# A transposed inverse made by a turn and a ScalarE copy, and a deviation by ScalarE's square root

## The edit

The transposed inverse of a level is no longer a product and a predicated copy: TensorE transposes the inverse that VectorE has just completed, and ScalarE copies all of it. Its places in the order are later. In the first norm, ScalarE takes the square root of variance plus epsilon and VectorE its reciprocal, where VectorE added epsilon and GpSimd raised to the power of -0.5. The second norm still takes GpSimd's power.

```diff
@@ -86,9 +86,9 @@
 AT = dict(proj0a=8, proj0b=28, silu0=37, sq0=43, sum0=50, proj1a=10, proj1b=48, silu1=57, sq1=66, sum1=99, proj2a=65,
           proj2b=79, silu2=97, sq2=102, sum2=104, proj3a=91, proj3b=103, silu3=106, sq3=109, sum3=110, seed=111,
           newt0=112, newt1=114, newt2=119, norm=120, vb=180, kb=125, kt=126, kbt=129, eye=139, eyet=96, kt_c=127,
-          kbt_c=131, dot=187, at=135, aa=136, nat=143, cp0=146, cpt0=161, z1=154, zc1=157, inv1=164, invt1=168, cp1=167,
-          cpt1=171, z2=172, zc2=175, inv2=176, invt2=177, cp2=181, cpt2=183, z3=185, zc3=190, inv3=194, invt3=203,
-          cp3=200, cpt3=206, z4=204, zc4=214, inv4=215, invt4=220, cp4=216, cpt4=231, z5=221, zc5=230, inv5=233, cp5=235,
+          kbt_c=131, dot=187, at=135, aa=136, nat=143, cp0=146, cpt0=161, z1=154, zc1=157, inv1=164, invt1=173, cp1=167,
+          cpt1=176, z2=172, zc2=175, inv2=176, invt2=186, cp2=181, cpt2=191, z3=185, zc3=190, inv3=194, invt3=205,
+          cp3=200, cpt3=215, z4=204, zc4=214, inv4=215, invt4=222, cp4=216, cpt4=231, z5=221, zc5=230, inv5=233, cp5=235,
           xk=239, g=245, p1=250, p2=252, cs=261, scan=263, spread=266, ts=267, y1=268, t1=275, osd=279, tr=278, u=285,
           o=287, osq=289, rms=292, rnewt0=293, rnewt1=294, rnewt2=296, on=301, to=305, to_c=307, res=295, wo=310,
           mom=314, rstd=315, shift=319, x1=323, x1t=324, x1t_c=331, logits=334, tanh=342, sc=367, r0=343, r1=344, r2=350,
@@ -130,7 +130,8 @@
         shared_gu, shared_down = sb("shared_gu", [P, 2 * NS * I]), sb("shared_down", [P, NS, D])
         tri_b, ones_b = sb("tri_b", [P, P], BF16), sb("ones_b", [P, P], BF16)
         share = sb("share", [P, P])
-        minus_half, half = sb("minus_half", [P, NT]), sb("half", [P, 1])
+        deviation = [sb(f"deviation{n}", [P, NT]) for n in range(2)]
+        minus_half, half, eps = sb("minus_half", [P, NT]), sb("half", [P, 1]), sb("eps", [P, 1])
         zero = sb("zero", [P, RW])
 
         xc = [sb(f"xc{n}", [P, KS + L]) for n in range(2)]
@@ -401,8 +402,8 @@
 
         @block.gpsimd
         def _(pool):
-            def inverse_std(b, tiles=NT):
-                pool.wait_ge(S.ve_done, b + 1)
+            def inverse_std(b, tiles):
+                pool.wait_ge(S.ve_done, b - B + 1)
                 pool.tensor_tensor(rstd[b % 2][:, 0:tiles], var_eps[b % 2][:, 0:tiles], minus_half[:, 0:tiles],
                                    ALU.pow).then_inc(S.rstd_done, 1)
 
@@ -416,15 +417,12 @@
                                         rows[:, NT * a + i, :], None).then_inc(scat[a], 16)
 
             pool.memset(minus_half[:, :], -0.5)
+            pool.memset(eps[:, :], LN_EPS)
             pool.memset(half[:, :], 0.5).then_inc(S.half_set, 1)
             pool.wait_ge(S.places_in, 16)
             pool.wait_ge(S.half_set, 1)
-            for _, a, n in sorted([(a * CYCLE + AT["rstd"], a, -1) for a in range(B)]
-                                  + [(a * CYCLE + at, a, n) for a in range(B) for n, at in enumerate(SPREAD)]):
-                if n < 0:
-                    inverse_std(a)
-                else:
-                    scatter(a, n)
+            for _, a, n in sorted((a * CYCLE + at, a, n) for a in range(B) for n, at in enumerate(SPREAD)):
+                scatter(a, n)
 
             for q in range(QUADS):
                 pool.wait_ge(S.go_done, q + 1)
@@ -490,9 +488,10 @@
                 for k in range(1, LEVELS):
                     if op == f"zc{k}":
                         act.wait_ge(S.z_mm, (LEVELS - 1) * a + k)
-                        if k >= 2:
-                            act.wait_ge(S.invt_mm, (LEVELS - 2) * a + k - 1)
                         act.activation(z_sb, fb[:, :], ACT.Copy).then_inc(S.z_done, 1)
+                    if op == f"cpt{k}":
+                        act.wait_ge(S.invt_mm, (LEVELS - 2) * a + k)
+                        act.activation(inv_t[n], fa[:, :], ACT.Copy).then_inc(S.invt_done, 1)
                 if op == "spread":
                     act.wait_ge(S.state_done, a + 1)
                     if a >= 1:
@@ -507,6 +506,9 @@
                     if a >= 1:
                         act.wait_ge(S.wo_mm, a)
                     act.activation(on_chan, ba[:, :], ACT.Copy).then_inc(S.ont_done, 1)
+                if op == "rstd":
+                    act.wait_ge(S.mv_done, a + 1)
+                    act.activation(deviation[n][:, :], mean_var[n][:, :, 1], ACT.Sqrt, bias=eps[:, 0:1]).then_inc(S.dev_done, 1)
                 if op == "x1":
                     act.wait_ge(S.nmr_done, a + 1)
                     for i in range(NT):
@@ -629,10 +631,15 @@
                 for i in range(tiles):
                     ins = dve.bn_aggr(mean_var[n][:, i, :], stats[:, i, :])
                 ins.then_inc(S.mv_done, 1)
+                if b < B:
+                    return
                 dve.wait_ge(S.mv_done, b + 1)
                 dve.tensor_scalar(var_eps[n][:, 0:tiles], mean_var[n][:, 0:tiles, 1], LN_EPS, None, ALU.add).then_inc(S.ve_done, 1)
 
             def shifted(b, tiles=NT):
+                if b < B:
+                    dve.wait_ge(S.dev_done, b + 1)
+                    dve.reciprocal(rstd[b % 2][:, :], deviation[b % 2][:, :]).then_inc(S.rstd_done, 1)
                 dve.wait_ge(S.rstd_done, b + 1)
                 dve.scalar_tensor_tensor(out=shift[b % 2][:, 0:tiles], in0=mean_var[b % 2][:, 0:tiles, 0], scalar=-1.0,
                                          in1=rstd[b % 2][:, 0:tiles], op0=ALU.mult, op1=ALU.mult).then_inc(S.nmr_done, 1)
@@ -689,10 +696,6 @@
                         dve.wait_ge(S.inv_mm, (LEVELS - 1) * a + k)
                         dve.wait_ge(S.inv_done, LEVELS * a + k)
                         dve.copy_predicated(by_tile(inv), mask_of(k, 0), by_tile(fc[:, :])).then_inc(S.inv_done, 1)
-                    if op == f"cpt{k}":
-                        dve.wait_ge(S.invt_mm, (LEVELS - 2) * a + k)
-                        dve.wait_ge(S.invt_done, (LEVELS - 1) * a + k)
-                        dve.copy_predicated(by_tile(inv_t[n]), mask_of(k, 1), by_tile(fa[:, :])).then_inc(S.invt_done, 1)
                 if op == "g":
                     dve.wait_ge(S.xk_mm, a + 1)
                     dve.scalar_tensor_tensor(out=g_sb, in0=by_tile(fb[:, :]), scalar=1.5, in1=qkv[n][:, :, D:2 * D],
@@ -1141,7 +1144,9 @@
                         pe.wait_ge(S.invt_done, (LEVELS - 1) * a + k)
                         tiles(fc, lambda i: blk(inv_t[n], i), lambda i: blk(z_sb, i)).then_inc(S.inv_mm, 1)
                     if op == f"invt{k}":
-                        tiles(fa, lambda i: blk(z_sb, i), lambda i: blk(inv_t[n], i)).then_inc(S.invt_mm, 1)
+
+                        pe.wait_ge(S.inv_done, LEVELS * a + k + 1)
+                        turned(fa, lambda i: blk(inv, i)).then_inc(S.invt_mm, 1)
                 if op == "xk":
                     pe.wait_ge(S.inv_done, LEVELS * (a + 1))
                     tiles(fb, lambda i: blk(inv, i), lambda i: qkv[n][:, i, D:2 * D]).then_inc(S.xk_mm, 1)
```

More of the change, by code:

```diff
@@ L230, in block_program @@
             sx_done sd_mm ksd_done osd_done y_done tr_mm u_done o_done osq_done t_done orms_done orr_done on_done
-            ont_mm ont_done res_mm wo_mm st_done mv_done ve_done rstd_done nmr_done x1_done x1t_mm x1t_done
+            ont_mm ont_done res_mm wo_mm st_done mv_done ve_done dev_done rstd_done nmr_done x1_done x1t_mm x1t_done
             logit_mm route_step tanh_done score_done
@@ L235, in block_program @@
             x1s_mm x1s_done sg_mm su_mm ss2_done m_done shy_mm base_done
-            col_mm col_done ntl_done cum_mm cut_done rest_mm pad_done ge_done wide_done e_mm
+            col_mm col_done ntl_done cum_mm cut_done rest_mm pad_done wide_done e_mm
             row_done wcol_done id_done zero_pad
```

## What the kernel has to compute

```python
A = einsum('bnihd,bnjhd->bnij', Kb, K)            # chunks of 64 tokens
T0 = eye(C) - tril(A, -1)
def body(i, T):                                   # rows one after another: T becomes (1 + tril(A, -1))^-1
    row = T[:, :, i]; acc = einsum('bnj,bnjc->bnc', row, T)
    ...
W, U = T @ Kb, T @ Vb
...                                               # diagonal state over the chunks, head RMS norm
x = layernorm(x + attention(x))                   # the first norm
# 64 experts, 8 per token, plus a shared expert
x = layernorm(x + routed(x) + shared(x))          # the second norm
```

## Baseline

| what | value |
|---|---|
| median of three runs | 879.55 us |
| the profiled execution's own time | 879.09 us |
| its span | 877.3 us |
| PE busy | 720.6 us (82%) |
| DVE busy | 501.1 us (57%) |
| ACT busy | 310.1 us (35%) |
| POOL busy | 546.5 us (62%) |
| stretch 212 to 256 us: PE, DVE, ACT, POOL busy | 38.77, 36.91, 14.22, 33.40 us |
| stretch 256 to 300 us: PE, DVE, ACT, POOL busy | 38.80, 36.77, 14.15, 33.07 us |

### Its profile

The page is one execution under the profiler, slowest core; times in us unless marked ns, Lnnn a source line. Parts: engine busy times, 40 slices in busy tenths (PEclk is TensorE's granted clock), DMA queues, the critical chain, the costliest instruction groups (busy, mean ns, idle before and its releaser), DMA issues.

```text
span 877.3 us, 17276 instructions
## 1 busy us (share of the span) xinstructions
PE 720.6 (82%) x5084; PEld 622.5 (71%) x5084; DVE 501.1 (57%) x1688; ACT 310.1 (35%) x835; POOL 546.5 (62%) x558
## 2 busy tenths in 40 slices
PE   5789898989797978686899899898898978961395
PEld 3577686768585857543559899798888978961385
DVE  2367979797979796757437534434443343330285
ACT  2223232424242423121136564644554546330032
POOL 0000277777777776767744777777777777777251
PEclk9799999989899998777699888988998998895599
DMA  7202041414141413112326444444434434311695
GB/s 197 77 1 89 15 142 61 146 61 146 57 146 57 135 58 98 61 51 83 100 71 153 126 122 117 109 111 116 113 102 121 112 102 110 109 40 52 257 408 215
DMA packets 89951, 97.48 MB, mean 111 GB/s; under 512 B 21837, under 2 KB 73781, under 8 KB 89860
## 3 DMA queue, kind: packets, MB, share of 16 engines
q1 hardware_dynamic: 66659, 58.29, 23.4%
q0 software_dynamic: 20992, 36.74, 12.4%
q10 hardware_dynamic: 2208, 1.35, 0.5%
HBM read 55.02 MB, written 42.34 MB: 111 GB/s over the span
## 4 chain that ended last, share of the span: by engine, by line
POOL 26%; PE 23%; issue 21%; DVE 18%; DMA 9%; ACT 1%; SPq 1%; POOLq 1%; ACTq 0%; DVEq 0%
POOL y_dram L434 16%; POOL rows_dram L415 9%; DMA y_dram<-arena 4%; DMA arena<-y_dram 3%; PE fc L1082 3%; PE pb L1107 2%; PE fa L1082 2%; PE pa L1107 2%; PE ba L1087 2%; PE fb L1082 2%; DVE arena L691 1%; PE bb L1082 1%; DVE arena L1030 1%; DVE arena L695 1%; PE pb L1087 1%
## 5 line engine op out<-in xcount | busy, mean ns | idle before, releaser
L434 POOL DMA_INDIRECT y_dram<-arena x272 | 266.3, 979 | 100.0 <-issue 77.1
L415 POOL DMA_INDIRECT rows_dram<-rows x256 | 254.8, 995 | 98.9 <-issue 77.3
L406 POOL TENSOR_TENSOR rstd<-var_eps,minus_half 128x2 f32<-128x2 f32 (+1 forms) x24 | 25.1, 1046 | 125.8 <-DVE var_eps L633 125.8
L590 ACT ACTIVATE arena<-weights 128x176 f32 x384 | 99.0, 336 | 0.7 <-issue 0.3
L1030 DVE TENSOR_TENSOR arena<-bb,arena 128x512 f32<-128x512 f32 x34 | 23.5, 692 | 93.3 <-DMA y_dram<-arena 85.2
L1030 DVE TENSOR_TENSOR arena<-ba,arena 128x512 f32<-128x512 f32 x34 | 23.5, 692 | 90.8 <-DMA y_dram<-arena 87.5
L1082 PEld LDWEIGHTS fb<-arena 128*128 128x128 f32 x384 | 47.2, 191 | 20.6 <-issue 11.3
L1082 PE MATMUL fb<-arena 128*128 128x128 f32 x384 | 52.8, 280 | 10.9 <-DVE arena L691 10.6
L1302 PE MATMUL ba<-weights,arena 88*128 x304 | 43.4, 293 | 21.0 <-DVE arena L1055 20.9
L1302 PE MATMUL bb<-weights,arena 88*128 x336 | 50.0, 302 | 11.9 <-DVE arena L1055 11.7
L495 ACT ACTIVATE arena<-fb 128x512 f32<-128x512 f32 x40 | 23.9, 597 | 100.2 <-PE fb L1082 100.2
(11 more groups left out here) (276 smaller groups left out, 1490.7 us busy)
## 6 DMA issues: line engine op xcount, KB each, us to landing
arena<-y_dram SPq DMA_DIRECT2D x16, 1024.0 KB, 12.0
arena<-rows_dram SPq DMA_DIRECT2D x192, 76.0 KB
weights<-experts SPq DMA_DIRECT2D x16, 608.0 KB, 6.4
arena<-rows_dram SPq DMA_DIRECT2D x128, 38.0 KB
y_dram<-arena POOLq DMA_INDIRECT x272
rows_dram<-rows POOLq DMA_INDIRECT x256, 2.3
xc<-x_chan SPq DMA_DIRECT2D x8, 256.0 KB, 3.7
x_res<-x_tok SPq DMA_DIRECT2D x8, 256.0 KB, 3.0
```

Of the source, the lines that this page charges most:

```text
L406: pool.tensor_tensor(rstd[b % 2][:, 0:tiles], var_eps[b % 2][:, 0:tiles], minus_half[:, 0:tiles], ALU.pow).then_inc(S.rstd_done, 1)
L415: pool.indirect_dma_start(rows_dram, bass.IndirectOffsetOnAxis(ap=slot_of(a)[:, i, k:k + 1], axis=0), rows[:, NT * a + i, :], None).then_i ...
L434: pool.indirect_dma_start(y_dram, bass.IndirectOffsetOnAxis(ap=go_to[:, t:t + 1], axis=0), y_sb[q % YRING][:, i, :], None, bounds_check=B ...
L590: ins = act.activation(w_here[q % 2][:, (parts(q) * i + h) * 2 * I:(parts(q) * i + h + 1) * 2 * I], weights[:, bass.ds(at[i], 2 * I)], ACT ...
```

## Forecast, written ahead of the run

VectorE and TensorE, with few gaps, were taken to bound periods of about 44 us; 2 us delay less 1.2 us saved adds 0.6 to 0.8 us each, about 5 us in all: 884 us, range 873 to 892 us.

## On the chip

The kernel now needs 0.67% more time.

The changed kernel takes 885.32 us (882.48 to 887.32), beside 879.03 us (877.58 to 883.56) for the kernel before on the same chips: a ratio of 1.0067, with a 95% interval of 1.0048 to 1.0085. It is slower by about 6 us. The profiled execution took 884.7 us, with a span of 882.9 us, 5.6 us longer than before's.

A forecast was written before the change was run, and what follows sets the result against it.

The forecast's parts named there:

- Two loads per sequence, for the square root and back.: ScalarE, first norm: the square root needs another table than SiLU and tanh, so two table loads per sequence, 1.28 us each.
- The first load stands behind the wait for the moments: ScalarE ahead of the square root: if so placed, statistics-to-shift takes about 0.6 us longer and the queued level copy is held up.
- The second load delays the tanh: ScalarE after x1, ahead of SiLU, the copy of x1 transposed and the tanh: tanh and routing start come 2 us later.
- the 1.2 us saved on VectorE behind it: VectorE behind the routing's start: two of the four removed predicated copies per sequence lie there, saving 1.2 us.
- a period grows by 0.6 to 0.8 us: Each sequence's period of about 44 us: 2 us delay less 1.2 us saved; about 5 us over seven or eight periods.
- The latency of the levels mostly hides behind the projections.: Inverse levels, now by transpose and ScalarE copy: their added latency is mostly covered by the projections; no size given.
- The scatters' tail gains nothing: GpSimd's scatters at the kernel's end: no gain, since the last routing comes later as well.
- The way to the other side: First load in ScalarE's idle time, tanh only 0.7 us later, periods 0.5 us or more shorter: about 875 us; faster 0.36.

## Review

### Why the prediction named the right time for the wrong reason

The number was right by luck. The main cause of the loss: ScalarE's square root needs another table than SiLU and tanh, and in the last two of eight sequences, where no next sequence runs beside, the switches stand in the chain that leads to the last scatters. With the norm of those two sequences alone put back to GpSimd's power, the kernel took 876.94 us, a ratio to before of 0.9992 (0.9976 to 1.0008), where the whole change had 885.32 us and 1.0067. More than half of the loss is not the loads' own time: with every load kept and seven unread matmuls added where the last inverse waits beside the seventh sequence's routing, the kernel took 879.75 us (ratio 1.0019). In the traces that part is TensorE's clock, which fell to half in the changed kernel (0.50 from 355 to 360 us) and stayed full with the added matmuls.

- **Two loads per sequence, for the square root and back.** Right, at 1.28 us each, in the first six sequences and in the eighth. The seventh has three: the one ahead of the tanh brought a table without SiLU, so the shared expert's SiLU needed another at 381.33 us.
- **The first load stands behind the wait for the moments, and makes the way from the statistics to the shift 0.6 us longer.** Wrong in seven of the eight sequences. In the sixth it ran 2.8 us ahead of the square root, in ScalarE's idle time, and moments to shift became 0.78 us shorter (1.03 against 1.81 us). Only the square root waits for the moments; the load of its table does not. In the eighth it did come behind the moments, since a copy stood ahead of it.
- **The second load delays the tanh, and the routing's first step with it, by 2 us.** Mis-sized: from the moments to the routing's first step it is 0.46 us more (7.04 against 6.58 us).
- **Less the 1.2 us saved on VectorE behind it, a period grows by 0.6 to 0.8 us, five us in all.** This is the step that failed: a period got shorter, 43.10 us in the mean of five against 43.58 us before. The delay of 2 us was 0.46 us. But the sum itself does not come out either. With 0.46 us less 1.2 us a period should lose 0.74 us, and it lost 0.48 us; in four other traces of the same six sequences it lost 0.10 to 0.37 us. With the norm changed alone, and nothing saved on VectorE, the first step came 0.24 us later, yet the mean period was 44.23 us, 0.64 us longer, and that kernel took 885.66 us. With the inverse changed alone the first step came 0.26 us later and the mean period was 0.2 us shorter, not 0.9. So the two halves of the change do not simply add up, and what sets a period stays open.
- **The latency of the levels mostly hides behind the projections.** Right for the last sequence, even without projections beside it: going back to the product there, beside the powers of the last two norms, changed nothing (876.87 us against 876.94 us). In the first sequence about 1 us shows: its moments stand at 81.00 us in the changed kernel and at 81.39 us with the inverse changed alone, against 80.09 us before and 80.07 us with the norm changed alone.
- **The scatters' tail gains nothing, as the last routing comes later too.** Right in that, and it is where the loss arose: the eighth sequence's scatters began 3.7 us later, though GpSimd had got rid of its powers. What I left out is that the last two sequences are not periods like the others. The seventh has no SiLU to take the load back, so it fell between the logits and the tanh; TensorE then waited 2.72 us and went on at the granted clock of 0.50 (1.2 GHz), with 2.05 us for what had taken 1.13, and VectorE waited 2.03 us for one of these products while the routing queued behind. The eighth has the shared expert's copy and SiLU around its square root, and pays for two loads in line, 1.74 us more from moments to x1 and about 2.1 us to the routing's count.

The way to the other side that I had named, a first load in idle time and a kernel of about 875 us, is what happened in the first six sequences, if with a smaller gain than the 0.5 us or more that I had given it; the forecast of 884 us was met by a loss that it did not contain. The Trainium skill ("TensorE: Matmul & The Clock Gate", section "HAM oscillation — how this bites in real kernels") tells of a kernel whose waits between bursts of matmuls throw TensorE's clock back. The changed kernel's trace agrees in that the clock fell during the wait of 2.72 us; but with the eighth norm alone by GpSimd's power the same wait left the clock full, so the wait alone does not decide it.

### What to carry to other kernels

Read the first and the last turns of a software pipeline by themselves: what hides behind the neighbour in the middle stands in the chain at the end, and an operation can take one form in the middle and another in the last turns. Before an activation function is added, look for what stands behind the load back: here with one that fell ahead of SiLU the routing's first step came 0.46 us later, and with one directly ahead of a tanh that everything waited for the chain grew by most of a table load, and TensorE's clock fell. A fall of the clock costs where another engine waits for the products: from 355 to 360 us VectorE lost 2.03 us to it in the changed kernel, and hardly anything with the last two norms by power, where the clock fell too (0.67) but two products later. Where small products wait in a chain, work that nobody reads can pay (879.75 us against 885.32 us).

### What the runs showed of the hardware that I had not expected

- A table load of ScalarE can run ahead of its activation's wait: in the changed kernel it started at 294.08 us and the square root, 1.54 us after the load's end, at 296.90.
- With seven matmuls of 128x384 in TensorE's waits the granted clock was 1.00 between 350 and 360 us, where it had been 0.61 and 0.50, and the kernel gained about 4.2 us. The clock is that of one trace each.
- The same wait of 2.72 us was followed by half the clock in the changed kernel and by the full clock in the one with the eighth norm by power (2.05 and 1.13 us for a product), though both run the same program up to there.
- Left open: of the 5.6 us between the spans, 1.9 us arise behind the start of the last scatters. The last one takes 3.98 us to land in the changed kernel and 3.06 us before. One scatter of the experts' results on GpSimd takes 983 to 985 ns in the four kernels measured that still switch tables in the seventh sequence, and 978 to 979 ns in the four (the one before among them) that do not, which is 1.1 to 1.9 us over 272 of them. No run was made to tell the cause of either.
